# Attention over images: the probability-value product as one fp32 product on two column halves, with denominators kept as rows

### What is the reference?

```python
qkv = group_norm(xf, gamma, beta) @ w_qkv + b_qkv
q, k, v = (heads(t) for t in jnp.split(qkv, 3, axis=-1))      # q, k scaled by 64 ** -0.25
scores = jnp.einsum('bhqd,bhkd->bhqk', q, k)
attn = jax.nn.softmax(scores, axis=-1)
out = jnp.einsum('bhqk,bhkd->bhqd', attn, v)
return (xf + out @ w_out + b_out).reshape(B, H, W, C)
```

### What does the change do?

The product with v takes `prob` and v in fp32 as they are. The 64 channels of a head are the stationary columns; queries 0 to 511 go to partitions 0 to 63 of a `pv` bank and queries 512 to 1023 to partitions 64 to 127 of the same bank, and heads alternate between two banks. The splitting of `prob` and of v goes. The denominators are ones (128x64) times the key sums, which leaves them on 64 rows for each half, laid out as `pv` is; VectorE takes the reciprocal of 128x512 and multiplies as it copies `pv` out. The path through DRAM and GpSimd's division go.

```diff
-        v_stack = sb("v_stack", [P, TT, NPAIR, 4, D], F32R)
+        v_all = sb("v_all", [P, TT, C])
-        recip = sb("recip", [P, TT])
+        recip = sb("recip", [P, HALF])
-        pv = ps("pv", [P, L])
+        pv = ps("pv", [P, 2, HALF])
...
                     pe.wait_ge(s_sum, body.b * (NH * NSUM) + NSUM * (h + 1))
-                    for qt in range(TT):
-                        mm = pe.matmul(bank[:, qt:qt + 1], key_sum[:, h % 2, tile(qt)], ones[:, 0:1],
+                    for i in range(NHALF):
+                        mm = pe.matmul(bank[D * i:D * i + D, :], ones[:, :], key_sum[:, h % 2, half(i)],
                                        start=True, stop=True)
...
             def step_pv(b, s):
                 h, kt = s // TT, s % TT
-                if kt == 0 and h > 0:
-                    pe.wait_ge(s_o, b * NH + h)
-                v = v_stack[:, kt, h // 2, 2 * (h % 2):2 * (h % 2) + 2, :].rearrange("p a d -> p (a d)")
-                pe.wait_ge(s_hi, b * STEPS + (s + 1))
-                for i in range(NHALF):
-                    pe.matmul(pv[:, half(i)], v, prob_hi[:, s % 2, half(i)], start=(kt == 0), stop=False)
-                pe.wait_ge(s_lo, b * STEPS + (s + 1))
-                for i in range(NHALF):
-                    mm = pe.matmul(pv[:, half(i)], v, prob_lo[:, s % 2, half(i)], start=False,
-                                   stop=(kt == TT - 1))
+                if kt == 0 and h > 1:
+                    pe.wait_ge(s_o, b * NH + h - 1)
+                v = v_all[:, kt, D * h:D * h + D]
+                pe.wait_ge(s_exp, b * STEPS + (s + 1))
+                for i in range(NHALF):
+                    mm = pe.matmul(pv[D * i:D * i + D, h % 2, :], v, prob[:, s % 2, half(i)],
+                                   start=(kt == 0), stop=(kt == TT - 1))
                 mm.then_inc(s_pv, 1)
...
                 if kind == "denominator":
-                    dve.reciprocal(recip[:, :], bank[:, 0:TT]).then_inc(taken, 1)
+                    if job[1] > 0:
+                        dve.wait_ge(s_o, body.b * NH + job[1])
+                    dve.reciprocal(recip[:, :], bank).then_inc(taken, 1)
+                    dve.wait_ge(taken, body.done(job))
+                    take_o(body.b, job[1])
...
+            def take_o(b, h):
                 rows = slice(D * (h % 2), D * (h % 2) + D)
-                dve.wait_ge(s_o_low, b * NH + (h + 1))
-                dve.tensor_tensor(o_cat[rows, h // 2, :], pv[rows, :], side[rows, :], ALU.add).then_inc(s_o, 1)
+                dve.wait_ge(s_pv, b * STEPS + TT * (h + 1))
+                for i in range(NHALF):
+                    half_rows = slice(D * i, D * i + D)
+                    a = dve.tensor_tensor(o_cat[rows, h // 2, half(i)], pv[half_rows, h % 2, :], recip[half_rows, :],
+                                          ALU.mult)
+                a.then_inc(s_o, 1)
```

More of the change, by code:

```diff
@@ L55 @@
 STEP_COST, PART_COST = 1.1, 0.9
-COST = {"x": 0.5, "group_mean": 0.1, "group_var": 0.1, "max": 0.2, "max_row": 0.2, "denominator": 1.8,
-        "reciprocal_row": 0.2, "qk": PART_COST, "v": PART_COST, "out": PART_COST}
+COST = {"x": 0.5, "group_mean": 0.1, "group_var": 0.1, "max": 0.2, "max_row": 0.2, "denominator": 1.0, "qk": PART_COST, "v": PART_COST, "out": PART_COST}
 READ = {"x": 0.96, "group_mean": 0.42, "group_var": 0.3, "qk": 2.86, "v": 1.27, "max": 0.96, "max_row": 0.28,
-        "denominator": 0.12, "reciprocal_row": 1.12, "out": 0.4}
+        "denominator": 0.9, "out": 0.4}
 def of_next(job):
@@ L135, in schedule @@
         ahead[at] = [("denominator", h)]
-        behind[at + 1].append(("reciprocal_row", h))
     tail = ahead[STEPS]
@@ L146, in schedule @@
         tail += whole(("v", 0)) + with_maxima(("v", 1), 0, 5) + [("denominator", NH - 1)]
-        tail += with_maxima(("v", 2), 0, 6) + with_maxima(("v", 3), 0, 7, [("reciprocal_row", NH - 1)])
+        tail += with_maxima(("v", 2), 0, 6) + with_maxima(("v", 3), 0, 7)
         tail += whole(("qk", *EARLY[0]), [], [("max_row", 0)]) + whole(("v", 4))
@@ L152, in schedule @@
     else:
-        tail += [("denominator", NH - 1), ("reciprocal_row", NH - 1)]
+        tail += [("denominator", NH - 1)]
         for tt in range(TT):
@@ L252, in build @@
         group = sb("group", [P, P])
-        ones = sb("ones", [P, 2])
+        ones = sb("ones", [P, D])
         bias_all = sb("bias_all", [P, C])
@@ L285, in build @@
         prob = sb("prob", [P, 2, L])
-        prob_hi = sb("prob_hi", [P, 2, L], F32R)
-        prob_lo = sb("prob_lo", [P, 2, L], F32R)
         key_sum = sb("key_sum", [P, 2, L])
-        recip = sb("recip", [P, TT])
-        recip_t = sb("recip_t", [TT, P])
+        recip = sb("recip", [P, HALF])
         side = sb("side", [P, L])
         o_cat = sb("o_cat", [P, NPAIR, L])
-        recip_dram = nc.dram_tensor("recip_dram", [2, TT, P], F32, kind="Internal").ap()
         def res(tt):
@@ L316, in build @@
         s_second_hi = [sem(f"s_second_hi{i}") for i in range(2)]
-        s_v_hi = sem("s_v_hi")
         s_bias = sem("s_bias")
@@ L323, in build @@
         s_exp = sem("s_exp")
-        s_hi = sem("s_hi")
-        s_lo = sem("s_lo")
         s_sum = sem("s_sum")
         s_pv = sem("s_pv")
-        s_o_low = sem("s_o_low")
         s_o = sem("s_o")
-        s_recip_row = sem("s_recip_row")
-        s_recip_all = [sem(f"s_recip_all{i}") for i in range(2)]
-        s_o_norm = sem("s_o_norm")
         s_res = [sem(f"s_res{i}") for i in range(NRES)]
@@ L369, in qk_hi_value @@
             return image_of(body, job) * (NPAIR * QK_ITEMS) + (QK_ITEMS * pair + QK_ORDER.index((which, i)) + 1)
-        def divided_at(s):
-            return s // TT - 2 if s % TT == 0 and s >= 2 * TT else None
         block = ctx.enter_context(nc.Block())
@@ L394, in load_x @@
                 elif body is not first:
-                    sp.wait_ge(s_v_hi, n * TT)
+                    sp.wait_ge(s_xn[0], n * (CT // 2))
                 sp.dma_start(xt[:, tt % 2, :], tokens(x_flat, start)).then_inc(s_x_load[tt % 2], 16)
@@ L412, in shift_row @@
                              ).then_inc(s_shift, 16)
[L414 to L423, removed]
             def load_res(body, tt):
@@ L430, in load_res @@
                     sums = early(b * (NH * NSUM) + NH * NSUM)
-                    sp.wait_ge(s_hi, steps)
-                    sp.wait_ge(s_lo, steps)
+                    sp.wait_ge(s_pv, steps)
                     sp.wait_ge(s_sum, sums)
@@ L458, in run @@
                             shift_row(body, job)
-                        if job[0] == "reciprocal_row":
-                            recip_rows(body, job)
                         if job[0] == "out":
@@ L528, in do @@
                         if job == ("out", 0):
-                            pe.wait_ge(s_o_norm, body.b * NH + NH)
+                            pe.wait_ge(s_o, body.b * NH + NH)
                     big(body, job, ct)
@@ L637, in _ @@
             for ct in range(CT):
-                mm = pe.matmul(pv[:, half(0)], side[:, tile(ct)], wout[:, ct, :],
+                mm = pe.matmul(pv[:, 0, :], side[:, tile(ct)], wout[:, ct, :],
                                start=(ct == 0), stop=(ct == CT - 1))
@@ L661, in do @@
                 taken = s_taken[body.bank(job)]
-                if kind in ("x", "qk", "v", "max_row", "reciprocal_row"):
+                if kind in ("x", "qk", "v", "max_row"):
                     act.wait_ge(s_filled[body.bank(job)], body.done(job))
@@ L674, in do @@
                 if kind == "v":
-                    act.activation(v_stack[:, job[1], :, 0::3, :],
-                                   bank.rearrange("p (a e d) -> p a e d", e=2, d=D), ACT.Copy).then_inc(s_v_hi, 1)
+                    act.activation(v_all[:, job[1], :], bank, ACT.Copy).then_inc(taken, 1)
                 if kind == "max_row":
@@ L681, in do @@
                     act.activation(neg_max[:, :], bank[0:TT, 0:P], ACT.Copy, scale=-1.0).then_inc(taken, 1)
[L682 to L685, removed]
             def step_exp(b, s):
@@ L690, in step_exp @@
                     h, kt = (s - 2) // TT, (s - 2) % TT
-                    act.wait_ge(s_lo, b * STEPS + (s - 1))
+                    act.wait_ge(s_pv, b * STEPS + (s - 1))
                     act.wait_ge(s_sum, b * (NH * NSUM) + NSUM * h + max(kt, 1))
                 act.activation(prob[:, s % 2, :], scores[:, s % 2, :], ACT.Exp, scale=SCALE).then_inc(s_exp, 1)
[L695 to L707, removed]
             def run(body):
@@ L712, in run @@
                         step_exp(body.b, s)
[L713 to L717, removed]
                     for job in ahead + behind:
@@ L792, in do @@
                     a.then_inc(taken, 1)
[L793 to L797, removed]
                 if kind == "max":
@@ L813, in do @@
                     dve.tensor_tensor(res(tt), bank, res(tt), ALU.add).then_inc(taken, 1)
[L815 to L822, removed]
-                rows = slice(D * (h % 2), D * (h % 2) + D)
```

(28 more changed lines are left out.)

### What does the profiler show before the change?

One profiled execution on the slowest core, in us unless ns is written; L12 is line 12 of the kernel. 1 busy time (PEld: TensorE's weight loads), 2 busy tenths in 40 slices (PEclk: granted clock), 3 DMA queues, 4 the chain that ended last, 5 costly groups with the idle time before them and its releaser, 6 DMA issues.

```text
span 5426.2 us, 60831 instructions
## 1 busy us (share of the span) xinstructions
PE 4924.3 (91%) x17224; PEld 2996.7 (55%) x17224; DVE 4058.2 (75%) x4584; ACT 2845.1 (52%) x3233; POOL 2891.8 (53%) x1178
## 2 busy tenths in 40 slices
PE   6989899898998989999899998989989899898997
PEld 2655556555555555555555555555655555555555
DVE  3886868768687786877868688686886858778686
ACT  1664636546465563645636366363664636546464
POOL 0654536545465464655545465454654646545466
PEclk8999999999999999999999999999999999999998
DMA  2111111111111111111111111111111111111111
GB/s 62 24 40 44 32 53 24 39 46 30 55 26 38 44 30 53 34 42 34 32 51 36 45 27 35 50 34 47 28 40 44 32 53 26 38 46 29 51 24 39
DMA packets 111339, 211.32 MB, mean 39 GB/s; under 512 B 17664, under 2 KB 19712, under 8 KB 110976
## 3 DMA queue, kind: packets, MB, share of 16 engines
q1 hardware_dynamic: 110976, 206.90, 13.8%
HBM read 105.13 MB, written 34.08 MB: 26 GB/s over the span
## 4 chain that ended last, share of the span: by engine, by line
PE 63%; DVE 19%; issue 14%; ACT 3%; POOL 0%; DVEq 0%; DMA 0%; SPq 0%; ACTq 0%; POOLq 0%
PE spare L504 31%; DVE prob_lo L819 9%; DVE mx L802 8%; PE spare L561 7%; PE pv L606 5%; PE pv L609 5%; PE scores L592 5%; PE scores L595 5%; PE spare L572 4%; DVE q_aug L789 1%; ACT prob_hi L699 1%; PE spare L539 1%; DVE bn L751 1%; ACT q_twin L671 1%; DVE v_stack L796 0%
## 5 line engine op out<-in xcount | busy, mean ns | idle before, releaser
L913 POOL TENSOR_TENSOR key_sum<-key_sum,prob 128x1024 f32<-128x1024 f32 x768 | 1981.8, 2580 | 1246.5 <-ACT prob L693 1234.0
L802 DVE TENSOR_REDUCE mx<-spare 128x1 f32<-128x512 f32 x2048 | 1372.9, 685 | 760.5 <-PE spare L561 754.2
L819 DVE TENSOR_TENSOR prob_lo<-prob,prob_hi 128x1024 fp32r<-128x1024 f32 x1024 | 1825.5, 1785 | 146.8 <-ACT prob_hi L699 142.3
L693 ACT ACTIVATE prob<-scores 128x1024 f32<-128x1024 f32 x1024 | 1048.8, 1024 | 695.1 <-PE scores L595 471.2
L699 ACT ACTIVATE prob_hi<-prob 128x1024 fp32r<-128x1024 f32 x1024 | 1083.0, 1058 | 335.1 <-PE pv L609 302.1
L561 PE MATMUL spare<-k_stack,q_twin 128*128 128x512 f32 x2048 | 1020.9, 504 | 195.9 <-DVE mx L802 96.5
L504 PE MATMUL spare<-xn,wqkv 128*128 128x512 f32 x2048 | 1026.0, 613 | 27.7 <-DVE xn L780 12.1
L561 PEld LDWEIGHTS spare<-k_stack,q_twin 128*128 128x128 f32 x2048 | 405.6, 198 | 740.4 <-DVE mx L802 361.9
L592 PE MATMUL scores<-q_twin,k_stack 128*128 128x512 f32 x2048 | 798.6, 472 | 0.3 <-DMA q_aug<-neg_max 0.3
L910 POOL TENSOR_TENSOR key_sum<-prob 128x1024 f32<-128x1024 f32 x128 | 334.0, 2610 | 670.7 <-ACT prob L693 654.6
L609 PE MATMUL pv<-prob_lo,v_stack 128*128 128x512 f32 x2048 | 675.6, 412 | 17.3 <-DVE prob_lo L819 17.3
(11 more groups left out here) (61 smaller groups left out, 3018.4 us busy)
## 6 DMA issues: line engine op xcount, KB each, us to landing
xt<-in_x SPq DMA_DIRECT2D x128, 256.0 KB, 2.7
k_aug<-k_stack SPq DMA_DIRECT2D x128, 256.0 KB, 3.2
q_twin<-q_twin SPq DMA_DIRECT2D x128, 256.0 KB, 3.0
side<-recip_dram SPq DMA_DIRECT2D x128, 256.0 KB, 3.4
prob<-in_x SPq DMA_DIRECT2D x128, 256.0 KB, 2.7
out<-prob SPq DMA_DIRECT2D x128, 256.0 KB, 2.0
wqkv<-in_w_qkv SPq DMA_DIRECT2D x4, 768.0 KB, 7.2
q_aug<-neg_max SPq DMA_DIRECT2D x128, 4.0 KB
```

The costliest lines, as they stand in the source:

```text
L693: act.activation(prob[:, s % 2, :], scores[:, s % 2, :], ACT.Exp, scale=SCALE).then_inc(s_exp, 1)
L802: dve.tensor_reduce(mx[:, qt, i:i + 1], bank, AX_X, ALU.max).then_inc(taken, 1)
L819: dve.tensor_tensor(prob_lo[:, s % 2, :], prob[:, s % 2, :], prob_hi[:, s % 2, :], ALU.subtract).then_inc(s_lo, 1)
L913: pool.tensor_tensor(total, total, prob[:, s % 2, :], ALU.add).then_inc(s_sum, 1)
```

### How fast was the old version?

| | |
|---|---|
| time, median of 3 runs | 5,434.5 us (5,427.5 to 5,437.9) |
| span of the profiled execution | 5,426.2 us |
| TensorE busy | 4,924.3 us, 91% |
| TensorE weight loads (overlap) | 2,996.7 us, 55% |
| VectorE busy | 4,058.2 us, 75% |
| GpSimd busy | 2,891.8 us, 53% |
| ScalarE busy | 2,845.1 us, 52% |
| chain that ended last | TensorE 63%, VectorE 19%, issue 14%, ScalarE 3% |

### What did the forecast say?

TensorE, busy 91%, was taken as the bound. From 5,434 us, product, denominators and waits summed to about 5,310 (halves in order), 4,950 (side by side) or 5,720 (serial); forecast 5,180 between the first two, range 4,880 to 5,720.

### Did it help?

New time over old: 1.0207, so slower.

The kernel after the change takes 5,545.1 us as a median of four runs (5,543.6 to 5,551.3), against 5,434.7 us before, also of four: slower by 2.1%, ratio 1.0207 (95% interval 1.0192 to 1.0221). TensorE's busy share stays at 91%, but VectorE falls from 75% to 50%, ScalarE from 52% to 29% and GpSimd from 53% to 41%. So work did go, and the time still grew.

A forecast was written before the change was run, and what follows sets the result against it.

The forecast's parts named there:

- the larger reciprocal and the division add little: On VectorE, for the denominators: the wider reciprocal and the multiplication were expected to cost little; no size was given.
- its sums: Three totals from 5,434 us, by how the product's column halves run: in order 5,310, fully overlapped 4,950, serial 5,720 us.
- The strongest way to the other side: In TensorE's product with v: column halves do not overlap at all, about 5,720 us; slower overall was given 0.34.
- the side-by-side case: TensorE's column halves fully overlap: 60 us off for the product, 130 for denominators, 300 for waits; about 4,950 us.
- The two other sums: Halves in order: 380 us added, 100 and 400 off, about 5,310; serial: 840 added, 550 off, about 5,720.
- the range of waits: TensorE's waits for VectorE: with the split gone from VectorE's queue, some 250 to 350 us come back.

### Why was the prediction wrong?

**The main cause.** The kernel became slower because VectorE's reciprocal of 128x512 takes 3.36 us, 128 times, and stands unbroken in the queue that also empties TensorE's two spare banks. Making that one operation short (8 columns, which leaves out the division for the other 504) and leaving everything else as changed took the kernel from 5,545 to 5,036 us: the reciprocal costs 509 us, and but for it the change would have brought 7%. Making the same operation wide in the kernel before, and nothing else, cost 405 us.

**The step that failed.** The prediction said that the larger reciprocal and the division add little, on a VectorE with room, and no term of its sums stands for them. There was room by the average (VectorE was busy for 75% before and 50% after), and it did not help. No duration was worked out: the trace before had a reciprocal only at 128x8 (0.21 us), one size that shows no price per column. The wide one takes 3.36 us, where a maximum over as many columns takes 0.69. It stands on an engine that frees buffers for the bottleneck, longer than two banks bridge: in one step TensorE stood still for 2.17 us until the reciprocal ended, and for 1.73 us more behind the division and the maxima.

**The range held by luck.** The 5,545 us lie inside the range of 4,880 to 5,720 us, but its upper end stood for column halves that run one after the other. They do not, so the range covers the time for a reason that did not occur.

**Nearly half of the cost is the clock.** With the long reciprocal TensorE is idle for 283 us more than with the short one. The remaining 226 us are the same matmuls, slower: the mean granted clock is 0.949 with it and 0.992 without it. In the profile the four product instructions that took 0.96 us in a stretch with a granted clock of 1.00 took 1.91 us behind two stalls, in a stretch of 8 us whose granted clock was 0.60. The Trainium skill, "TensorE: Matmul & The Clock Gate" (What's actually happening), has the clock follow how busy TensorE has been; these rows agree.

**The strongest way to the other side was the wrong one.** It was named as two column halves that do not overlap. They overlap: four fp32 instructions on column halves take 0.91 to 1.01 us from start to start, and 1.72 us in series on the full array. The Trainium skill, "TensorEngine Tiling (Array Packing)", Key Properties, says that different tiles can execute in parallel, and that a change of tiling mode drains TensorE. The trace agrees with the first. Of the second it shows a cost at the changes of shape, not its cause: a step in which TensorE never idles grew from 3.58 to 3.87 us, of which 0.09 us lie ahead of the halves and 0.11 us in the projection behind them. The prediction's sum for the side-by-side case had the product 60 us cheaper in all and no edges. Measured, it is dearer. The 0.28 us of this step times 1,024 would be 290 us, an upper estimate. With the product alone changed, TensorE's busy time grew by 81 us while its mean clock rose from 0.961 to 0.975; that is about 160 us less at the lower clock, which by itself would take about 80 us off the busy time. So the product costs some 160 us, by estimate.

**The gain was real, and smaller than its own sum.** Column halves side by side were forecast to give 4,950 us: 60 us off for the product, 130 for the denominators and 300 for waits, from a stated range of 250 to 350. The waits were sized rightly: with the product alone changed, TensorE's idle time fell from 502 to 206 us, 296 us less. But its busy time grew by 81 us, and the kernel took 5,220 us, 210 us less than before. The new denominators with a short reciprocal took it on to 5,036 us, 183 us more, where 50 to 130 were forecast; this step also drops the small transposes and the way through DRAM, and leaves out most of the reciprocal's work. So apart from the long reciprocal the sum was off by 86 us. The two other sums were not consistent with the range of waits: one took off 400 us for them, the other 550 for waits and denominators together, and no row shows either.

**A row that was misread.** The forecast of the waits pointed to TensorE's weight loads waiting 362 us for maxima. After the change the same row reads 349 us, and with the product alone changed it reads 261 us:

```profile
PEld spare L554 <- DVE mx L767: 261.3, 360, 4.1
```

In that run the row fell by 101 us while TensorE's idle time fell by 296. Before the change the weight loads of this one line waited 740 us in all, and TensorE's matmuls were idle for 502 us at all lines together, so weight loads also wait beside running matmuls. The row does not measure what a wait costs; the idle time before the matmuls does. That 296 us came near the forecast is not to the row's credit.

**What holds TensorE.** Freeing the denominators' bank early, by a copy on ScalarE, did not help; it made the kernel 101 us slower than the change (5,646 us), since TensorE filled that bank with the next maximum, and that too waited behind the reciprocal. Cutting the reciprocal into four pieces with maxima between them, on top of that copy, gave 5,362 us with no less VectorE work. So the unbroken stay in VectorE's queue costs 284 us beside the run with the copy alone, and freeing the bank without changing that queue brings nothing. The kernel with the pieces stays 326 us above the run with the short reciprocal. In the profiles TensorE idles for 209 us more there: waits for VectorE's maxima grow by 173 us and waits for its normalized input by 40. The rest is busy time, 107 us more for the same matmuls at a mean clock of 0.970 instead of 0.992. So VectorE still holds TensorE; whether by its 473 us of reciprocal time or by their place in the queue was not separated. Of the kernels that compute everything, the fastest is the one with the new product and the old denominators, whose reciprocal has 8 columns: 5,220 us.

### What carries over to other kernels?

Before a small operation is widened, work out its price per column from two sizes, not from other operations of the same width; a division on VectorE isn't a copy. On an engine that empties the bottleneck's buffers, look at the longest unbroken stay in its queue and compare it with what the buffers can bridge; the busy share says nothing about it. And look at the clock behind the stalls of TensorE, not at its idle time alone. Here 283 us more of idle time came with 226 us more of busy time for the same matmuls, and in the kernel before with the wide reciprocal 213 us with 194; but with the bank freed early it was 97 us with 7, so the second part has to be measured.

### What did the hardware show?

The reciprocal in fp32 on 128 partitions took, as medians, 208 ns for 8 columns, 937 ns for 128 and 3,357 ns for 512, so about 6.3 ns a column, from PSUM and from SBUF alike (3,353 ns); a multiplication of 512 columns (64 partitions) took 689 ns, or 1.3 ns a column. The Trainium skill, "VectorE: DVE Perf Modes" (Walkthrough: the 8-slice pipeline in each mode), calls Reciprocal an iterative divide with a repeat count of 8; that it takes several times a multiplication agrees. Two fp32 products on column halves, four instructions, ran at almost twice the pace of the full array: 0.91 against 1.72 us.
